# A decoder layer on eight cores: rows of maxima moved ahead on the sync queue, w2 loaded in halves, the last self-attention batch normalised on ScalarE, maxima seven steps ahead

## The chip, the cores and the metric

The kernel runs on the eight cores of one Trainium2 chip. The batch of 32 is divided, four items to a core, and the cores exchange nothing. The metric is the device time in microseconds of the slowest core. Engines are TensorE (PE in the rows, with its weight loads as PEld), VectorE (DVE), ScalarE (ACT), GpSimd (POOL) and SyncE (SP), which here only issues DMAs. Each engine runs its own list of instructions in order; semaphores make it wait for others. GpSimd issues some DMAs too.

## What is computed

Self-attention, cross-attention to a context and a quantised feed-forward part, each with a residual and a layer norm:

```python
x = _layernorm(x + _L0_attn_ref(x, Wq, Wk, Wv, Wo))          # 16 heads of 32, scores over (512 / 32) heads, causal, softmax
x = _layernorm(x + _L0_xattn_ref(x, ctx_2048, ctx_2048, gamma))
x = _layernorm(x + _L0_ffn_ref(x, w1, b1, ln_g, ln_b, w2, b2))

# cross-attention, for an item [128, 512]: 8 heads of 16 rows, the 512 columns are the positions
qk = einsum('bhdq,bhdl->bhql', qh, kh) * scale               # 512 x 512 for each head
ret = gamma * einsum('bhql,bhdl->bhdq', softmax(qk), vh)

# feed-forward: x to int8 steps by its row's maximum, w to -1, 0, 1 by its mean magnitude
h = gelu(silu(bitlinear158(x, w1, b1)))                      # 512 -> 2048
h = layer_norm(h, ln_g, ln_b)
return bitlinear158(h, w2, b2)                               # 2048 -> 512
```

An item has 128 rows of 512 floats; w1 and w2 have 4 MB each.

## The kernel before, in words

There are three stages for the four items (batches 0 to 3) of a core.

**Self-attention** (functions under `self_attention`) runs as a pipeline over steps t. Its normalised result x1 goes to DRAM (`store_x1`), and so do three bf16 parts of x1 and of the context (`store_parts`); from these parts `load_stacks(b, g)` makes the stacked operands `b_xs` and `b_cs` of cross-attention, nine DMAs for each half g of the heads. w2 and w1 pass through the four 1 MB pieces of the tile `stage` here for the sums of their magnitudes (`load_ffn`, `sum_ffn` on ScalarE). On the sync queue everything stands in one order written by hand (lines 227 to 249).

**Cross-attention** needs the maximum of every row of scores ahead of the scores themselves. So every score matrix is multiplied twice: once for the maximum (line 1090 one by one in `first`, line 1102 in pairs in `max_unit`; VectorE reduces, lines 1015 and 1028), and once with the negated maxima as two more rows of the operand (`score`, line 1132). `rows_of_maxima(b, g)` on VectorE turns 16 columns of maxima into rows, and `store_max(b, g)` (line 867, four DMAs) writes them into `b_xs`. Batch 0's 32 maxima are taken in the gaps of the last self-attention batch (`last_steps`, the calls of `first`); TensorE's loop starts when all of them are there (line 1157). The loop has 8 steps for each batch, 32 in all. A step has four scores, two pairs of maxima of the next batch (so 16 pairs, 8 steps ahead), and the products of the step before with the values (`products`, line 1117). Steps of batch 3 have no maxima; they carry `early(n)`, the start of the feed-forward part. ScalarE takes the exponentials (line 982) and copies the sums to `b_heads` (`copy_heads`; the last one, `heads(3,1)`, is copied by VectorE, line 1063). `store_heads` writes them to DRAM, `load_den` reads the denominators back as a compact tile (line 882), VectorE inverts them (`reciprocals(b)`, lines 1034 and 1038), `store_rden` writes them (line 887), and `load_x2(b)` (lines 1417, 1418, 1422) brings sums, x1 and the broadcast reciprocals. Line 1422 waits until the store of line 887 has landed.

**GpSimd** waits until the last x1 has landed in DRAM (line 1333 is its first work after that), makes `b_vT` of batch 1 (`values`, line 945), and quantises w1 and then w2, each in four pieces of 128x2048 and three passes (lines 1388, 1397, 1399). After each piece of w1 it loads the same piece of w2 into `stage` (line 1402, 1 MB). `values(3)` follows, then ln_g, ln_b and b2 as broadcasts (lines 1327 to 1329, 2.25 MB), then `residual(b)` (lines 1442 and 1444), which forms x2 of batch b from what `load_x2(b)` brought. `x2_rstd(b)` and `x2_rms(b)` are small steps of GpSimd in the middle of VectorE's `x2_tile(b)` (line 1668 to line 1699), after which x2 is quantised.

**Feed-forward**: batch 0 goes up inside the steps of batch 3, the rest in `finish()` of each engine, in an order written by hand.

## Time and profile before

| | us |
|---|---|
| median of 3 runs | 305.41 (302.21 to 305.44) |
| the profiled execution, device time | 308.03 |
| its slowest core, core 3, first to last instruction | 306.2 |
| the other seven cores | 290.8 to 300.1 |

| engine of core 3 | busy us | share of the span |
|---|---|---|
| PE | 244.8 | 80% |
| DVE | 211.7 | 69% |
| ACT | 185.8 | 61% |
| POOL | 184.3 | 60% |

The profile is of the slowest core, and all rows are of it unless another is named. A row of a timeline gives the start in us, the length in us, engine, line and operation, how many instructions were merged, and in brackets how long the engine had been idle before and what released it. A row of the queue (SPq) is a DMA's issue, not its transfer. Batch and half stand in no row; they follow from the order of the program.

### The profile page before, as it was taken

How to read it: one execution, taken by the hardware profiler on the slowest of the kernel's cores; microseconds unless marked ns; L12 is line 12 of the kernel's file. 1: busy time of each engine (PE TensorE's matmuls, PEld its weight loads, DVE VectorE, ACT ScalarE, POOL GpSimd, SP SyncE). 2: the span in 40 equal slices, each digit the busy share in tenths (PEclk: the TensorE clock that was granted, in tenths of full speed). 3: DMA queues.
4: the chain of work that ended last, by engine and by line, in shares of the span. 5: the costliest groups of instructions: out<-in, count | busy, mean ns of one | idle time of the engine just before them, and what ended most of it. 6: DMA issues, size and time to landing. Idle time of an engine off the chain costs nothing.

```text
span 306.2 us, 4046 instructions; the slowest of 8 cores (290.8 to 306.2 us)
## 1 busy us (share of the span) xinstructions
PE 244.8 (80%) x1302; PEld 116.0 (38%) x1302; DVE 211.7 (69%) x301; ACT 185.8 (61%) x371; POOL 184.3 (60%) x198
## 2 busy tenths in 40 slices
PE   0574998999986987699999799999997581974492
PEld 0452786878854532222222122222222230431250
DVE  0375575657869799778788567797332896998873
ACT  1462459588578600466676546677788979697310
POOL 4948095577932342042999699981624878785821
PEclk9998788888885677588888868899999877877988
DMA  6995104809679676016396948348222300000011
GB/s 109 332 339 213 36 0 120 295 19 328 199 153 287 202 178 186 18 47 162 69 256 182 269 161 166 111 110 305 87 86 76 93 15 1 1 2 0 0 68 68
DMA packets 18981, 40.96 MB, mean 134 GB/s; under 512 B 5904, under 2 KB 9296, under 8 KB 16784
## 3 DMA queue, kind: packets, MB, share of 16 engines
q1 hardware_dynamic: 18016, 34.16, 39.1%
q0 software_dynamic: 944, 6.55, 6.7%
...
## 4 chain that ended last, share of the span: by engine, by line
PE 40%; SPq 15%; DMA 14%; DVE 10%; POOL 10%; issue 6%; ACT 3%; POOLq 0%; DVEq 0%; ACTq 0%
PE bank L1132 7%; PE sums L1117 7%; SPq L859 6%; PE bank L607 6%; PE wide L1102 5%; DMA scratch_x_part<-a_x_part 4%; DVE b_smax L1028 3%; SPq L202 3%; DMA stage<-in_wvT 3%; PE sums L1897 3%; DMA b_den<-scratch_heads 3%; DMA scratch_heads<-b_heads 2%; PE wide L658 2%; SPq L867 1%; PE wide L667 1%
## 5 line engine op out<-in xcount | busy, mean ns | idle before, releaser
L982 ACT ACTIVATE b_prob<-bank 128x512 f32<-128x512 f32 x128 | 70.8, 601 | 49.1 <-PE bank L1132 49.0
L1028 DVE TENSOR_REDUCE b_smax<-wide 128x2 f32<-128x1024 f32 x48 | 56.3, 1218 | 16.3 <-PE wide L1102 16.3
L1132 PE MATMUL bank<-b_xs,b_cs 98*128 98x512 bf16 x128 | 48.1, 431 | 4.0 <-DMA b_xs<-b_max_rows 3.4
L1117 PE MATMUL sums<-b_prob,b_vT 128*32 128x512 f32 x256 | 38.7, 680 | 0.2 <-ACT b_heads L973 0.2
L1102 PE MATMUL wide<-b_cs,b_xs 96*128 96x512 bf16 x96 | 34.1, 442 | 2.6 <-DVE b_smax L1028 2.6
L1132 PEld LDWEIGHTS bank<-b_xs,b_cs 98*128 98x128 bf16 x128 | 10.6, 103 | 44.6 <-ACT b_prob L982 25.3
L387 ACT ACTIVATE a_prob<-wide,a_neg_max 128x128 f32<-128x128 f32 x64 | 22.6, 402 | 4.2 <-DVE a_neg_max L491 4.2
L607 PE MATMUL bank<-a_w_hi,a_xT_hi 128*128 128x512 f32 x48 | 15.6, 453 | 11.7 <-ACT a_w_hi L348 11.7
L1859 PE MATMUL wide<-c_w,c_xqT 128*128 128x512 bf16 x64 | 18.6, 446 | 4.4 <-ACT stage L1611 1.9
L1015 DVE TENSOR_REDUCE b_smax<-bank 128x1 f32<-128x512 f32 x32 | 20.2, 683 | 1.9 <-PE bank L1090 1.9
L280 POOL TENSOR_TENSOR a_q_sin<-a_q_raw,a_sin 128x256 f32<-128x256 f32 x8 | 9.1, 1156 | 17.6 <-ACT a_q_raw L355 17.6
L1102 PEld LDWEIGHTS wide<-b_cs,b_xs 96*128 96x128 bf16 x96 | 10.2, 110 | 19.0 <-issue 11.6
L491 DVE TENSOR_REDUCE a_neg_max<-wide 128x4 f32<-128x512 f32 x16 | 10.1, 684 | 10.4 <-PE wide L658 10.4
L440 ACT ACTIVATE a_magnitude<-stage 128x1024 bf16<-128x1024 f32 x16 | 16.9, 1056 | 0.6
L1090 PE MATMUL bank<-b_cs,b_xs 96*128 96x512 bf16 x32 | 15.1, 503 | 1.8 <-ACT a_v L363 1.0
L1388 POOL TENSOR_SCALAR stage<-stage,w_mean,w_neg_mean 128x2048 f32<-128x2048 f32 x8 | 16.3, 2034 | 0.2
L1397 POOL TENSOR_SCALAR stage<-stage,w_scale 128x2048 f32<-128x2048 f32 x8 | 15.9, 1982 | 0.8
L607 PE MATMUL bank<-a_w_lo,a_xT_hi 128*128 128x512 f32 x48 | 14.7, 433 | 1.4 <-DVE a_w_lo L460 1.4
L1399 POOL TENSOR_SCALAR c_w<-stage 128x2048 bf16<-128x2048 f32 x8 | 15.2, 1899 | 0.7
L607 PEld LDWEIGHTS bank<-a_w_hi,a_xT_hi 128*128 128x128 f32 x48 | 10.1, 221 | 14.6 <-issue 11.6
L387 ACT ACTIVATION_READ_ACCUMULATOR a_prob<-wide,a_neg_max 128x1 f32 x64 | 15.5, 243 | 0.0
L499 DVE TENSOR_TENSOR a_prob<-a_prob,a_rden 128x512 f32<-128x512 f32 x16 | 15.0, 936 | 0.5
...
## 6 DMA issues: line engine op xcount, KB each, us to landing
stage<-in_w2T SPq DMA_DIRECT2D x4, 1024.0 KB, 10.3
stage<-in_w1T SPq DMA_DIRECT2D x4, 1024.0 KB, 8.4
stage<-in_w2T POOLq DMA_DIRECT2D x4, 1024.0 KB, 8.3
...
```

The costliest lines, as they stand in the source:

```text
L387: last = act.activation(prob[:, j, c, :], s_ps[j][:, c * P:(c + 1) * P], ACT.Exp, bias=neg_max[:, j, c:c + 1], accum_out=den[:, j, c:c + 1])
L440: act.activation(magnitude[:, :], w_stage[:, at:at + F // 2], ACT.Abs, accum_out=w_abs[:, m, 2 * c + half:2 * c + half + 1]).then_inc(ffn_ ...
L607: last = pe.matmul(out, *products[n], start=(n == 0), stop=(n == len(products) - 1))
L859: sp.dma_start(tile[p][g][XD * band:XD * (band + n), :, :], src[:, XG * g:XG * (g + 1), :]).then_inc(stack_ld[p][g], 16)
L982: act.activation(prob[k % 8][:, :], e_ps[bank_of(UNITS * b + k)][:, :], ACT.Exp, scale=0.25).then_inc(exp_done, 1)
L1015: dve.tensor_reduce(smax[g][:, e, j, qc:qc + 1], e_ps[k % BANKS][:, :], AX.X, ALU.max, negate=True).then_inc(max_done, 1)
L1028: dve.tensor_reduce(smax[g][:, :, j, qc], m_ps[u % 2][:, :, :], AX.X, ALU.max, negate=True).then_inc(max_done, 1)
L1102: last = pe.matmul(m_ps[u % 2][:, e, :], *max_operands(b, slot, qc, e), start=True, stop=True)
L1117: last = pe.matmul(av_ps[2 * XD * h:2 * XD * (h + 1), :], vT[b % 2][:, lc, XG * g + h, :], prob[(XG * n + 2 * j + e) % 8][:, :], start=(lc ...
L1132: pe.matmul(e_ps[bank_of(UNITS * b + 2 * u + e)][:, :], cs[p][g][0:ROWS, 2 * e + j, lc * P:(lc + 1) * P], xs[p][g][0:ROWS, 2 * e + j, :], ...
L1388: pool.tensor_scalar(part, part, w_mean[:, m:m + 1], w_neg_mean[:, m:m + 1], ALU.min, ALU.max).then_inc(w_clipped, 1)
L1859: pe.matmul(h_ps[:, n, :], xqT[b % 2][:, c, :], w1[:, c, n * D:(n + 1) * D], start=(c == 0), stop=False)
```

## The change

It has these parts.

- The sync queue's order at the end of self-attention: parts of the context ahead of the w1 loads; `store_max(0, 0)` ahead of batch 1's stacks; `store_max(0, 1)` and each half of the stacks on their own.
- In the loop `store_max` comes ahead of the stacks that were in front of it, `load_den(b-1)` behind `load_cT(b+1)`, the b1 rows ahead, and `store_rden` inside `load_x2`.
- w2 is loaded in two halves of 512 KB for each piece, the second after the next piece has been clipped: eight DMAs where four were.
- The last self-attention batch is normalised on ScalarE: 16 activations of 128x128 in place of four VectorE operations of 128x512.
- Maxima are taken 14 pairs (seven steps) ahead: `first` takes 28, TensorE's loop starts after these, and step 0 of batch 3 has the last two pairs.
- The steps of self-attention's last batch are mixed with `first` in another way.
- GpSimd forms x2 of batch 1 (`residual(1)`) in `early`, ahead of `x2_rstd(0)`. VectorE's `reciprocals(2)` stands behind `early(2)`; `x2_tile(2)` moves from `finish` to step 7 of batch 3, which is ahead of the copy of `heads(3,1)`.

```diff
@@ sync, end of self-attention
-        for t in range(1, NB + 3):
+        for t in range(1, NB):
...
+        store_normalised(0)
+        load_stacks(0, 0)
+        load_stacks(0, 1)
+        load_ctx(NB - 1)
+        load_x(NB - 2)
+        store_parts(NB - 2, "c_part", c_split, c_part, cpart_st)
+        load_ffn(6)
+        load_ffn(7)
+        store_normalised(1)
+        store_parts(NB - 1, "c_part", c_split, c_part, cpart_st)
+        store_max(0, 0)
+        load_x(NB - 1)
+        load_stacks(1, 0)
+        store_normalised(NB - 2)
+        store_max(0, 1)
+        load_stacks(1, 1)
+        store_normalised(NB - 1)
@@ scalar
+        def normalise(b, j):
+
+            act.wait_ge(rden_done, 4 * b + j + 1)
+            for c in range(KC):
+                last = act.activation(prob[:, j, c, :], prob[:, j, c, :], ACT.Copy, scale=rden[:, j, c:c + 1])
+            last.then_inc(norm_done, 1)
@@ cross-attention
-    FIRST = UNITS
+    AHEAD = 14
+    FIRST = 2 * AHEAD
@@ sync, step(b) of the loop
                 store_max(b, 1)
+                if b + 1 < NB:
+                    load_stacks(b + 1, 1)
                 store_heads(b - 1, 1)
-                load_den(b - 1)
             if b + 1 < NB:
                 load_cT(b + 1)
-            if b + 2 < NB:
-                load_stacks(b + 2, 0)
+            if b > 0:
+                load_den(b - 1)
+            else:
+                weights["of"].load_b1_rows(sp)
             if b == NB - 1:
                 load_x2(b - 1, lambda: store_rden(b - 1))
             if b + 1 < NB:
                 store_max(b + 1, 0)
-            if 0 < b < NB - 1:
-                store_rden(b - 1)
-            store_heads(b, 0)
             if b + 2 < NB:
-                load_stacks(b + 2, 1)
+                load_stacks(b + 2, 0)
+            store_heads(b, 0)
             if 0 < b < NB - 1:
-                load_x2(b - 1, lambda: None)
+                load_x2(b - 1, lambda: store_rden(b - 1))
@@ gpsimd
                         weights["of"].clip(pool, b, c)
+                        if KC * b + c in range(1, KC + 1):
+                            weights["of"].load_w2(pool, KC * b + c - 1, 1)
                         weights["of"].round(pool, b, c)
@@ vector, the loop
-                if n == (KC if b == NB - 1 else KC + 1) and b > 0:
+                if n == KC + 1 and 0 < b < NB - 1:
                     reciprocals(b - 1)
...
                 if b == NB - 1:
                     early(n)
+                    if n == 2:
+                        reciprocals(b - 1)
@@ tensor, the loop
-            pe.wait_ge(max_done, maxima(1))
+            pe.wait_ge(max_done, FIRST)
@@ round() and load_w2() of the weights
-                pool.dma_start(part, t_in["w2T"][:, c * F:(c + 1) * F]).then_inc(w_ld[c], 16)
+                self.load_w2(pool, c, 0)
+
+        def load_w2(self, pool, c, half):
+
+            pool.wait_ge(w_done, c + 1)
+            cols = slice(c * F + half * F // 2, c * F + (half + 1) * F // 2)
+            pool.dma_start(stage[:, cols], t_in["w2T"][:, cols]).then_inc(w_ld[c], 16)
@@ gpsimd of the feed-forward part
         def early():
             residual(0)
+            residual(1)
@@ vector of the feed-forward part
+            elif n == 7:
+                x2_tile(2)
...
             xq_transposed(1)
-            x2_tile(2)
             rest()
```

Three places of the order matter below. First GpSimd's list from `values(3)` on, where rows that read `c_x<-c_head_rden` and `c_x<-c_x` are `residual` of the next batch. Before:

```order
L945 TENSOR_SCALAR b_vT<-b_cT_in 128x32x16
L1327 DMA c_ln_g<-in_ln_g 128x2048
L1328 DMA c_ln_b<-in_ln_b 128x2048
L1329 DMA c_b<-in_b 128x512
L1442 TENSOR_TENSOR c_x<-c_head_rden 128x512
L1444 TENSOR_TENSOR c_x<-c_x 128x512
L1451 TENSOR_SCALAR c_up_var<-c_up_mv 128x1
L1453 TENSOR_TENSOR c_up_rstd<-c_up_var,c_neg_half 128x1
```

And the same place of the changed kernel:

```order
L978 TENSOR_SCALAR b_vT<-b_cT_in 128x32x16
L1366 DMA c_ln_g<-in_ln_g 128x2048
L1367 DMA c_ln_b<-in_ln_b 128x2048
L1368 DMA c_b<-in_b 128x512
L1486 TENSOR_TENSOR c_x<-c_head_rden 128x512
L1488 TENSOR_TENSOR c_x<-c_x 128x512
L1486 TENSOR_TENSOR c_x<-c_head_rden 128x512
L1488 TENSOR_TENSOR c_x<-c_x 128x512
L1495 TENSOR_SCALAR c_up_var<-c_up_mv 128x1
```

`residual(1)` has moved ahead of the small steps of batch 0 that VectorE waits for. Second the sync queue's list late in batch 2 of the loop, from `store_max(3, 0)` to the last load of `load_x2(1)`. Before:

```order
L867 DMA b_xs<-b_max_rows 2x16x32 x4
L887 DMA scratch_rden<-b_rden 128x32
L873 DMA scratch_heads<-b_heads 128x512
L1417 DMA c_head_rden<-scratch_heads 128x1x512
L1418 DMA c_x<-scratch_x 128x512
L1422 DMA c_head_rden<-scratch_rden 128x1x512
```

And in the changed kernel:

```order
L901 DMA b_xs<-b_max_rows 2x16x32 x4
L907 DMA scratch_heads<-b_heads 128x512
L1461 DMA c_head_rden<-scratch_heads 128x1x512
L1462 DMA c_x<-scratch_x 128x512
L921 DMA scratch_rden<-b_rden 128x32
L1466 DMA c_head_rden<-scratch_rden 128x1x512
```

The store of the reciprocals of batch 1 stands three DMAs later, right ahead of the load that waits for it. Third VectorE's list around the copy of `heads(3,1)`. Before:

```order
L1034 RECIPROCAL b_rcp<-b_den 128x32
L1038 TENSOR_SCALAR b_rden<-b_rcp,b_gamma 128x32
L1063 COPY b_heads<-sums 128x512
L1707 TENSOR_SCALAR c_xqT<-bank 128x512
L1709 CAST c_undqT<-bank 3x128
L1668 BN_STATS c_up_bn<-c_x 128x6
```

And in the changed kernel, from the start of `x2_tile(2)`:

```order
L1708 BN_STATS c_up_bn<-c_x 128x6
L1711 BN_AGGR c_up_mv<-c_up_bn 128x2
L1716 TENSOR_SCALAR c_x<-c_x,c_up_mv,c_up_rstd 128x512
L1719 TENSOR_REDUCE c_up_max<-c_x 128x1
L1727 TENSOR_SCALAR c_up_top<-c_up_max,c_up_rms 128x1
L1730 RECIPROCAL c_up_inv<-c_up_top 128x1
L1732 TENSOR_SCALAR c_up_q<-c_up_inv,c_up_rms 128x1
L1739 TENSOR_SCALAR c_x_rnd<-c_x,c_up_q 128x512
L1101 COPY b_heads<-sums 128x512
L1747 TENSOR_SCALAR c_xqT<-bank 128x512
```

`x2_tile(2)`, eight operations long, was behind the copy and is now ahead of it.

## Rows read from the trace of the kernel before

**Rows 1.** Cores: span and mean granted TensorE clock.

```profile
core 1: 300.1 us, clock 0.894
core 2: 299.3 us, clock 0.836
core 3: 306.2 us, clock 0.823
core 5: 299.2 us, clock 0.902
```

**Rows 2.** Chain of work that ended last: start us, length us, what.

```profile
161.41 4.74 DMA scratch_heads<-b_heads
166.16 8.04 DMA b_den<-scratch_heads
...
233.95 0.69 DVE b_heads L1063
...
240.77 1.99 DMA scratch_rden<-b_rden
242.77 3.67 DMA c_head_rden<-scratch_rden
```

**Rows 3.** Timeline of PE: first score, a step, the delayed step, loop's end.

```profile
125.07 1.01 PE L1132 MATMUL bank<-b_xs,b_cs 98*128 98x512 bf16 x2 [3.45 <-DMA b_xs<-b_max_rows]
176.05 0.70 PE L1102 MATMUL wide<-b_cs,b_xs 96*128 96x512 bf16 x2 [2.11 <-DVE b_smax L1028]
216.26 0.40 PE L1844 MATMUL wide<-c_ident_b,c_x_rnd 128*128 128x128 bf16 x4 [0.70 <-DVE c_x_rnd L1699]
231.78 2.10 PE L1117 MATMUL sums<-b_prob,b_vT 128*32 128x512 f32 x16
```

**Rows 4.** Timeline of DVE.

```profile
117.47 5.45 DVE L1015 TENSOR_REDUCE b_smax<-bank 128x1 f32<-128x512 f32 x9
174.23 0.35 DVE L1034 RECIPROCAL b_rcp<-b_den 128x32 f32<-128x32 f32 x1 [3.16 <-DMA b_den<-scratch_heads]
201.51 0.34 DVE L1034 RECIPROCAL b_rcp<-b_den 128x32 f32<-128x32 f32 x1
217.27 0.27 DVE L1709 CAST c_undqT<-wide 3x128 fp32r<-3x128 f32 x1
219.77 0.69 DVE L1668 BATCH_NORM_STATS2 c_up_bn<-c_x 128x6 f32<-128x512 f32 x1 [2.23 <-POOL c_x L1444]
224.82 0.34 DVE L1034 RECIPROCAL b_rcp<-b_den 128x32 f32<-128x32 f32 x1
240.11 0.35 DVE L1034 RECIPROCAL b_rcp<-b_den 128x32 f32<-128x32 f32 x1
```

**Rows 5.** Timeline of POOL.

```profile
139.44 0.10 POOL L1333 MEMSET c_neg_half<- 128x1 f32 x1 [5.37 <-DMA scratch_x<-a_x]
165.66 0.58 POOL L1402 DMA_DIRECT2D stage<-in_w2T  x1 [0.30 <-POOL c_w L1399]
172.72 0.57 POOL L1402 DMA_DIRECT2D stage<-in_w2T  x1 [0.30 <-POOL c_w L1399]
175.92 0.61 POOL L945 TENSOR_SCALAR b_vT<-b_cT_in 128x512 f32<-128x512 f32 x1 [2.64 <-DMA b_cT_in<-in_ctxT]
194.77 2.04 POOL L1388 TENSOR_SCALAR stage<-stage,w_mean,w_neg_mean 128x2048 f32<-128x2048 f32 x1
201.41 0.58 POOL L1327 DMA_DIRECT2D c_ln_g<-in_ln_g  x1
212.26 0.19 POOL L1451 TENSOR_SCALAR c_up_var<-c_up_mv 128x1 f32<-128x1 f32 x1 [6.56 <-DVE c_up_mv L1671]
217.11 1.28 POOL L1442 TENSOR_TENSOR c_x<-c_head_rden 128x512 f32<-128x512 f32 x1 [0.31 <-DMA c_head_rden<-scratch_rden]
231.78 1.28 POOL L1442 TENSOR_TENSOR c_x<-c_head_rden 128x512 f32<-128x512 f32 x1 [6.27 <-DMA c_head_rden<-scratch_rden]
```

**Rows 6.** Timeline of the sync queue.

```profile
121.09 5.31 SPq L867 DMA_DIRECT2D b_xs<-b_max_rows  x8
203.10 0.33 SPq L887 DMA_DIRECT2D scratch_rden<-b_rden  x1
213.23 0.64 SPq L1422 DMA_DIRECT2D c_head_rden<-scratch_rden  x1
```

**Rows 7.** DMA issues of the core: count, KB each, median us from issue to landing.

```profile
stage<-in_w2T POOLq DMA_DIRECT2D x4, 1024.0 KB, 8.3
scratch_rden<-b_rden SPq DMA_DIRECT2D x4, 16.0 KB, 4.0
```

**Rows 8.** ACT, one exponential of self-attention and one magnitude.

```profile
90.33 0.36 ACT L387 ACTIVATE a_prob<-wide,a_neg_max 128x128 f32<-128x128 f32 x1
109.69 0.60 ACT L404 ACTIVATE a_oT_hi<-sums 128x512 fp32r<-128x512 f32 x1 [4.35 <-PE sums L680]
```

**Rows 9.** Core 6, POOL and sync queue: the same transfers around the ln_g load.

```profile
189.53 0.64 SPq L1422 DMA_DIRECT2D c_head_rden<-scratch_rden  x1
...
189.65 0.58 POOL L1327 DMA_DIRECT2D c_ln_g<-in_ln_g  x1
...
202.82 1.27 POOL L1442 TENSOR_TENSOR c_x<-c_head_rden 128x512 f32<-128x512 f32 x1 [1.85 <-DMA c_head_rden<-scratch_rden]
```

More of the change, by code:

```diff
@@ L724, in last_steps @@
             pe.wait_ge(v_done, NB)
-            first(0, 3)
-            for j in range(HPC):
-                transpose_prob(b, j)
-                first(3 + j, 4 + j)
+            first(0, 5)
+            transpose_prob(b, 0)
+            first(5, 7)
+            transpose_prob(b, 1)
             first(7, 9)
             for part in range(3):
+                out_projection(b - 1, part, 3)
                 first(9 + part, 10 + part)
-                out_projection(b - 1, part, 3)
+            transpose_prob(b, 2)
+            transpose_prob(b, 3)
             for part in range(KC):
@@ L736, in last_steps @@
             first(16, 18)
-            for part in range(3 * KC):
+            for part in range(6):
                 first(18 + part, 19 + part)
-                out_projection(b, part, 3 * KC)
-            first(18 + 3 * KC, 32)
+                out_projection(b, part, 6)
+            first(24, 28)
         for t in range(NB):
@@ L821, in late, with maxima @@
         return probs
-    def maxima(b, u=0):
-        return u if b == 0 else UNITS + PAIRS * (b - 1) + u
+    def maxima(p):
+        return 2 * p if p <= AHEAD else AHEAD + p
     def stacks_loaded(b):
@@ L1162, in tensor, with feed_forward @@
         return begin, first, main
-    return late, ones, (sync, gpsimd, scalar, vector, tensor)
-def feed_forward(nc, ctx, NB, t_in, scratch, stage, spare, w_tiles, psum, sems, out):
+    return late, ones, maxima(PAIRS * NB), (sync, gpsimd, scalar, vector, tensor)
+def feed_forward(nc, ctx, NB, t_in, scratch, stage, spare, w_tiles, psum, sems, maxima_total, out):
     N1 = F // D
@@ L1564, in finish @@
             up_scale(0)
-            x2_tile(1)
+            x2_rstd(1)
+            x2_rms(1)
+            undo_scale(1)
+            up_scale(1)
             residual(2)
```

96 lines of the change are left out of this document (46 added, 50 removed).

## The prediction

> **What bounds the kernel now.** I read the cores first [rows 1]. Cores 2 and 3 have a mean granted clock of 0.82 to 0.84, the others about 0.9, and the slowest core is core 3 at 306.2 us. The profiled execution took 308.03 us, 1.8 more than that, and 2.6 more than the median of the runs, 305.41. I work out a change of core 3's span and apply it to both.
>
> The chain of waits comes second [rows 2]. Near the end it goes through VectorE's copy of the last heads (233.95), the store of the last reciprocals (240.77) and the load that brings them back. The last reciprocals start at 240.11 [rows 4], and 66.1 us follow to the end of the span. Nothing in those 66.1 us is changed, so **the question is when the reciprocals of batch 3 start.**
>
> Third, TensorE [rows 3]. Its loop starts at 125.07, after 3.45 us of waiting for the rows of maxima. Its last products end at 233.9. The reciprocals of batches 0 and 1 stand at 174.23 and 201.51 [rows 4], one batch of eight steps apart, so an undisturbed step takes 3.41 us. One place in the loop is disturbed: VectorE waits 3.16 us for the denominators of batch 0 [rows 4], whose load took 8.04 us from its issue at 166.16 [rows 2], right behind 1 MB of w2 that GpSimd issued at 165.66 [rows 5]. TensorE then waits 2.11 us at 176.05 [rows 3]; with the wait just before it, and after a longer step, 3.85 us are lost there against steps of 3.41.
>
> Fourth, GpSimd [rows 5]. It starts when the last x1 has landed (139.44), reaches the load of ln_g at 201.41, and idles 6.56 us ahead of the small step of batch 0 at 212.26. It had waited for VectorE there, not for data. `residual(1)` starts at 217.11, as soon as its reciprocals are there. Their store was issued at 203.10, the load at 213.23 [rows 6]: the store of 16 KB took 10.1 us to land, and the load another 3.9. The median of the four stores is 4.0 [rows 7], and the last store and load took 1.99 and 3.67 [rows 2]. The slow one is that which was issued 1.7 us behind the start of ln_g, ln_b and b2, 2.25 MB.
>
> **The start of the loop.** TensorE's loop waited for 32 maxima, of which the last nine took 5.45 us, 0.60 each, to 122.92 [rows 4], and then for `store_max`, issued at 121.09 [rows 6] behind the stacks. Four singles less make 122.92 - 2.4 = 120.5, and the first rows, ready some 10 us earlier, are now stored ahead of the stacks. That is 4.5 us of gain. The sixteen activations of 128x128 are not in the trace. The nearest row is an exponential of the same shape, 0.36 us [rows 8], as an upper bound; 0.25, an estimate from the spacing of such rows, the lower one. They make 4.0 to 5.8 us, which lie in ScalarE's waits for TensorE (4.35 us at 109.69 [rows 8]). I take 0; without that cover up to 1.5 us. The pairs that replace four singles stand in steps of the loop in which VectorE has room.
>
> **The loop.** At most the 3.85 us come back. The denominators' load now stands 512 KB behind w2, not 1 MB, and is issued at about the same time, while VectorE wants them 4.5 us earlier. I can only bound it: 3.67 us [rows 2] or 8.04 after an issue at 165.5 is 169 to 173.5, against a need at 174.23 - 3.16 - 4.5 = 166.6. With the second half of batch 2's stacks, needed 4.5 us earlier too, I keep a loss d of 1 to 5 us, and take 2.
>
> **GpSimd.** The last x1 lands some 1.6 us earlier (four singles less ahead of it, 2.4, less up to 0.8 for ScalarE's part). The wait of 2.64 us for the context at 175.92 [rows 5] goes; four more DMA issues at 0.57 to 0.65 come, 2.5. So ln_g is issued at 201.41 - 1.6 - 0.1, about 199.8. The halves of w2 cost nothing else: the last load was issued at 172.72, is first used at 194.77 [rows 5], and takes 8.3 [rows 7]. Without that cover each late half would cost GpSimd what it is late.
>
> **The reciprocals of batch 1.** They start at 201.51 - 4.5 - 3.85 + d = 193.2 + d. Their store stands behind four stores of maxima, 2.7 us (5.31 for eight [rows 6]), and three DMAs of about 0.6 each: 197.7 + d. It lands 2.0 later, so the load is issued at about 199.8 + d. With d = 2 that is 2 us **behind** ln_g, as good as at the same time. How long such a load takes, core 6 shows [rows 9]: issued at 189.53, 0.12 us ahead of its ln_g at 189.65, it released GpSimd only at 202.82, 13.2 us behind ln_g's issue. On core 3 it was 217.11 - 0.31 - 201.41 = 15.4. So the reciprocals of batch 1 arrive 13.2 to 15.4 us after ln_g, whether the store or the load collides.
>
> **What is late next.** Before, that delayed only `residual(1)`; now x2_rstd(0) stands behind it on GpSimd, and with it all of `x2_tile(0)`. Residual(1) (1.28 and the like, 2.6) ends at R = 199.8 + 13.2 to 15.4 + 2.6 = 215.6 to 217.8. From there rows of before give a chain in series:
> x2_tile(0) from the small step to the last cast, 212.26 to 217.54 [rows 4, 5], 5.3; x2_tile(1), 219.77 to 224.82 [rows 4], 5.05; reciprocals(2), which now stand behind it, to `residual(2)`, 224.82 to 231.78 [rows 4, 5], 6.95; residual(2), 2.6; `x2_tile(2)`, now inside step 7, 5.05; then the copy of heads(3,1) behind it, its store, the load of the denominators, 6.16 by 233.95 to 240.11 [rows 2, 4], of which some was waiting for x2_tile(2), so 4.5 to 6.2, I take 5.2. The sum is 30.1 us: the last reciprocals start at R + 30.1 = 245.7 to 247.9 against 240.11. **That is 5.6 to 7.8 us slower.** The point from which it decides is R = 210.0; later than that loses time. TensorE's products end before: about 21.7 us behind R (transposes to end of loop were 216.26 to 233.88 [rows 3], plus 4), some 3 us ahead of the end of x2_tile(2).
>
> I take +6.7: 314.7 for a run like the profiled one, 312 beside the median.
>
> **The rivals.**
>
> B, no collision. The load may share the queues fairly, or come through ahead. Then GpSimd is at residual(1) with its data about 200 + d + 3.9, or after its own work (three issues 1.7, residual(0) 2.6), 204.1; R is 206.7 to 208.5, the last reciprocals start at 236.8 to 238.6, which is -3.3 to -1.5, and up to +1.5 with d = 5. That is 302 to 307, 304 in the middle. For it speaks the median of 4.0 us for the stores of this size [rows 7]; against it the 10.1 us of that same store and the 13.2 on core 6.
> The Trainium skill (DMA: Bandwidth & Descriptors, Queues, rings and completion order) states that each DMA engine takes turns between its queues packet by packet. By that rule a small transfer gets its turn soon beside 2.25 MB, and the time would be that of B, about 304. The 10.1 us in [rows 6] do not agree with it.
>
> C, the other side: faster. The order of the load and ln_g depends on the clock. On a core with the higher clock a batch is shorter, the reciprocals of batch 1 come 5 us or more ahead of ln_g, and GpSimd's list, not the load, sets R at 6.9 us behind ln_g's issue. If the slowest core of most executions is no longer one of low clock, the time is that of the others, whose spans are 299.2 to 300.1 now [rows 1]. I put them near 299.6, since their gain ahead of the loop is partly spent on waiting for GpSimd: 301.4. It decides when the load is issued 3 us or more ahead of ln_g. For it: the shortest run of before took 302.21, which the low-clock cores of the profiled one could not. Against it: two of three took 305.4, and core 3 had the low clock.
>
> D, the change doesn't do what it says: the denominators of batch 0 and the stacks are as late as before (d = 3.85 to 5). This is held in A and B: in A it moves nothing, since R hangs on ln_g.
>
> **How the numbers follow.** A, the forecast, 0.43: 311 to 313.2, and to 316 with the upper bounds of the copy (1.0) and of ScalarE's part (1.5). B 0.25: 302 to 307. C 0.32: 300 to 302.4. A measurement of this kernel can tell about 1%, that is 302.4 to 308.5, from no change. So faster 0.32, the same 0.25, slower 0.43. Since both signs hold weight the range is 300 to 316; the forecast's own is 310 to 316.
>
> **What would show it.** In the changed profile TensorE's first score of cross-attention at 120 to 121 says that the start is right. A recip(0) of VectorE with a wait of under 5 us bounds d. The step that decides is GpSimd's wait ahead of the second line of `residual` after ln_g: if it is 5 us or more and the reciprocals arrive over 13 us behind ln_g's issue, A holds, and TensorE's transposes of x2 of batch 0 come 4 us behind. With no wait there B or C holds; then the clocks of the cores say which. The forecast fails if the load is issued early enough, if it passes 2.25 MB undisturbed, or if VectorE had slack that this chain doesn't see.

## The result and the profile after

| | before | changed |
|---|---|---|
| median of four executions, us | 305.17 (302.21 to 305.44) | 320.15 (318.52 to 321.66) |
| profiled execution: slowest core's span | 306.2 (core 3) | 318.6 (core 6) |
| mean of the eight spans | 298.4 | 314.3 |

The ratio is 1.050, with an interval of 1.041 to 1.059: the change makes the kernel 5% slower, 15 us. The forecast was slower by 6.7, with a range up to 316. Executions come in a faster and a slower state, and a ratio with an interval compares those of the faster one alone.

The cores of the changed kernel, span and mean granted clock, to be laid beside [rows 1]:

```profile
core 0: 308.7 us, clock 0.897
core 1: 317.0 us, clock 0.879
core 3: 317.4 us, clock 0.868
core 4: 312.1 us, clock 0.898
core 6: 318.6 us, clock 0.886
```

No core of this execution has the low clock of cores 2 and 3 in [rows 1], and the shortest span, 308.7, is longer than the longest before, 306.2. So it is nothing that only a core with a low clock meets.

The chain of waits that ended last, for [rows 2]. Columns are start, length and what it is:

```profile
159.50 6.84 DMA scratch_heads<-b_heads
166.36 4.30 DMA b_den<-scratch_heads
...
206.06 9.46 DMA scratch_rden<-b_rden
215.55 3.71 DMA c_head_rden<-scratch_rden
219.32 1.27 POOL c_x L1486
```

The store and the load of batch 1's reciprocals, off the chain before, are now in it, 13.2 us together, and GpSimd's `residual(1)` follows. TensorE, for [rows 3]; in brackets how long it had been idle and what released it:

```profile
121.02 0.61 PE L1171 MATMUL bank<-b_xs,b_cs 98*128 98x512 bf16 x2 [1.86 <-DVE b_smax L1050]
146.45 0.60 PE L1171 MATMUL bank<-b_xs,b_cs 98*128 98x512 bf16 x2 [1.78 <-DMA b_xs<-b_max_rows]
153.06 0.61 PE L1141 MATMUL wide<-b_cs,b_xs 96*128 96x512 bf16 x2 [3.17 <-DMA b_cs<-scratch_c_part]
172.89 1.03 PE L1141 MATMUL wide<-b_cs,b_xs 96*128 96x512 bf16 x2 [3.79 <-DVE b_smax L1064]
213.48 1.03 PE L1171 MATMUL bank<-b_xs,b_cs 98*128 98x512 bf16 x2 [5.09 <-DMA b_xs<-b_max_rows]
226.02 0.61 PE L1885 MATMUL wide<-c_ident_b,c_x_rnd 128*128 128x128 bf16 x4 [3.90 <-DVE c_x_rnd L1739]
```

The loop starts when its 28th maximum is there, and no longer waits for stored rows. But then it has three waits up to 172.89 where [rows 3] show one, and two more near the end. The wait of 1.78 is new on every core (1.8 to 2.6 us; before at most 0.7 there), that for the stacks on seven of the eight (1.3 to 4.8). VectorE, for [rows 4]:

```profile
170.69 0.35 DVE L1072 RECIPROCAL b_rcp<-b_den 128x32 f32<-128x32 f32 x1 [3.05 <-DMA b_den<-scratch_heads]
198.80 0.31 DVE L1072 RECIPROCAL b_rcp<-b_den 128x32 f32<-128x32 f32 x1
215.40 2.50 DVE L1064 TENSOR_REDUCE b_smax<-wide 128x2 f32<-128x1024 f32 x2 [6.49 <-PE wide L1141]
218.50 0.65 DVE L1708 BATCH_NORM_STATS2 c_up_bn<-c_x 128x6 f32<-128x512 f32 x1
219.29 0.18 DVE L1711 BATCH_NORM_AGGREGATE c_up_mv<-c_up_bn 128x2 f32<-128x6 f32 x1
222.91 0.55 DVE L1716 TENSOR_SCALAR c_x<-c_x,c_up_mv,c_up_rstd 128x512 f32<-128x512 f32 x1 [3.43 <-POOL c_up_rstd L1497]
232.45 0.35 DVE L1072 RECIPROCAL b_rcp<-b_den 128x32 f32<-128x32 f32 x1
250.69 0.35 DVE L1072 RECIPROCAL b_rcp<-b_den 128x32 f32<-128x32 f32 x1 [3.40 <-DMA b_den<-scratch_heads]
```

The two pairs of maxima at 215.40 are new at this place: in the kernel before none were left in batch 3. `x2_tile(0)` starts behind them, at 218.50, 19.7 us behind the reciprocals of batch 1. GpSimd, for [rows 5], and the sync queue, for [rows 6]:

```profile
198.56 0.58 POOL L1366 DMA_DIRECT2D c_ln_g<-in_ln_g  x1
219.32 1.27 POOL L1486 TENSOR_TENSOR c_x<-c_head_rden 128x512 f32<-128x512 f32 x1 [16.49 <-DMA c_head_rden<-scratch_rden]
220.66 1.28 POOL L1488 TENSOR_TENSOR c_x<-c_x 128x512 f32<-128x512 f32 x1
222.03 0.19 POOL L1495 TENSOR_SCALAR c_up_var<-c_up_mv 128x1 f32<-128x1 f32 x1
238.39 1.27 POOL L1486 TENSOR_TENSOR c_x<-c_head_rden 128x512 f32<-128x512 f32 x1 [5.18 <-DMA c_head_rden<-scratch_rden]
```

```profile
141.92 0.59 SPq L1362 DMA_DIRECT2D c_b_rows<-c_b_hi  x1
142.56 2.71 SPq L901 DMA_DIRECT2D b_xs<-b_max_rows  x4
198.90 3.69 SPq L901 DMA_DIRECT2D b_xs<-b_max_rows  x4
206.06 0.32 SPq L921 DMA_DIRECT2D scratch_rden<-b_rden  x1
215.55 0.64 SPq L1466 DMA_DIRECT2D c_head_rden<-scratch_rden  x1
```

GpSimd stands 16.49 us at `residual(1)`. The small step of batch 0 at 222.03 had been queued behind it; its statistics had been there since 219.47, so `residual(1)`, done at 221.94, came last.

One core says little on sums, so the timelines of all eight are cut at the same five places. In this table each number is a mean in us over the cores of one profiled execution: S is the start of TensorE's loop (its first score), r0 to r3 are the starts of the four reciprocals, the last stretch runs to the end of the span. The last two columns are the time from r1 to the start of `residual(1)`, and GpSimd's wait there. e1 to e16 are the experiments below, listed here so that they can be compared.

| kernel | S | S-r0 | r0-r1 | r1-r2 | r2-r3 | r3-end | r1 to residual(1) | wait |
|---|---|---|---|---|---|---|---|---|
| before | 121.1 | 44.1 | 28.2 | 23.7 | 15.3 | 66.0 | 16.0 | 0.5 |
| changed | 119.8 | 48.3 | 27.9 | 32.7 | 18.5 | 67.2 | 19.6 | 13.7 |
| e1 | 116.3 | 48.3 | 29.1 | 28.0 | 19.1 | 67.2 | 20.4 | 0.1 |
| e2 | 120.2 | 48.6 | 28.1 | 27.6 | 20.3 | 66.4 | 12.1 | 8.3 |
| e3 | 123.0 | 45.7 | 26.4 | 30.5 | 19.2 | 66.9 | 17.4 | 11.2 |
| e4 | 123.2 | 46.7 | 26.6 | 23.8 | 17.0 | 66.2 | 15.6 | 0.0 |
| e5 | 120.2 | 46.7 | 29.8 | 30.7 | 18.5 | 67.5 | 17.6 | 11.3 |
| e6 | 122.3 | 51.7 | 29.6 | 30.1 | 19.3 | 67.4 | 16.9 | 14.1 |
| e7 | 125.4 | 47.5 | 27.5 | 32.7 | 18.9 | 67.4 | 19.6 | 14.8 |
| e8 | 120.2 | 47.6 | 28.1 | 28.5 | 17.4 | 66.5 | 20.8 | 0.0 |
| e9 | 124.7 | 46.2 | 27.0 | 25.1 | 15.1 | 66.2 | 17.4 | 1.7 |
| e10 | 119.5 | 46.4 | 34.9 | 25.8 | 17.2 | 67.3 | 18.1 | 0.0 |
| e11 | 121.7 | 49.3 | 31.6 | 25.4 | 18.6 | 67.3 | 12.1 | 9.2 |
| e12 | 124.8 | 45.9 | 31.9 | 24.1 | 15.6 | 65.9 | 16.4 | 0.0 |
| e13 | 122.4 | 47.6 | 28.7 | 26.7 | 17.8 | 66.3 | 17.3 | 2.5 |
| e14 | 122.4 | 42.7 | 27.0 | 25.0 | 16.0 | 66.8 | 17.3 | 0.5 |
| e15 | 121.4 | 46.8 | 29.4 | 27.2 | 17.5 | 66.5 | 18.1 | 2.7 |
| e16 | 121.0 | 48.9 | 28.7 | 31.6 | 18.6 | 67.0 | 18.5 | 13.9 |

From before to changed that is -1.3, +4.2, -0.3, +9.0, +3.2 and +1.2, together +16 for a mean span that grew by 15.9. The time came in at two places: 4 us ahead of r0, and **12 us between r1 and r3**. S and S-r0 differ with the clock (S-r0 is 43.0 on the six cores of before with the higher clock and 47.3 on the two with the lower), so at the higher clock alone S-r0 grew by 5.3. The stretch from r1 to r2 hardly does (23.7 on both).

### The profile page after: what moved, and what is told of

The parts are those of the page before. It is cut to its first block, busy times and chain, and to the rows that moved or that the text cites. A ratio compares the mean times of both kernels' runs of the same rounds, so it can differ in the third digit from the quotient of the medians.

```text
span 318.6 us, 4060 instructions; the slowest of 8 cores (308.7 to 318.6 us)
## 1 busy us (share of the span) xinstructions
PE 234.2 (73%) x1302; PEld 109.2 (34%) x1302; DVE 211.1 (66%) x295; ACT 188.6 (59%) x387; POOL 184.4 (58%) x202
## 4 chain that ended last, share of the span: by engine, by line
DMA 24%; PE 18%; POOL 16%; DVE 14%; SPq 12%; ACT 8%; issue 8%; POOLq 0%; DVEq 0%; ACTq 0%
DMA scratch_rden<-b_rden 5%; DVE b_smax L1064 4%; DMA c_head_rden<-scratch_rden 3%; DMA stage<-in_wvT 3%; SPq L893 3%; SPq L901 3%; DMA scratch_heads<-b_heads 3%; DMA scratch_c_part<-a_c_part 2%; PE sums L638 2%; PE wide L1900 2%; PE wide L1141 2%; DMA scratch_x_part<-a_x_part 2%; DMA b_den<-scratch_heads 2%; PE bank L1171 2%; DVE b_smax L1050 2%
## 5 line engine op out<-in xcount | busy, mean ns | idle before, releaser
L1017 ACT ACTIVATE b_prob<-bank 128x512 f32<-128x512 f32 x128 | 69.5, 600 | 60.7 <-PE bank L1171 60.6
L1064 DVE TENSOR_REDUCE b_smax<-wide 128x2 f32<-128x1024 f32 x50 | 58.8, 1219 | 20.7 <-PE wide L1141 20.5
L1171 PE MATMUL bank<-b_xs,b_cs 98*128 98x512 bf16 x128 | 45.7, 408 | 9.1 <-DMA b_xs<-b_max_rows 6.9
L1141 PE MATMUL wide<-b_cs,b_xs 96*128 96x512 bf16 x100 | 32.4, 407 | 11.0 <-DVE b_smax L1064 7.8
L1171 PEld LDWEIGHTS bank<-b_xs,b_cs 98*128 98x128 bf16 x128 | 10.2, 100 | 47.7 <-ACT b_prob L1017 20.0
L638 PE MATMUL bank<-a_w_hi,a_xT_hi 128*128 128x512 f32 x48 | 14.7, 431 | 12.7 <-ACT a_w_hi L360 10.8
L1050 DVE TENSOR_REDUCE b_smax<-bank 128x1 f32<-128x512 f32 x28 | 18.2, 683 | 8.5 <-PE bank L1128 8.5
L1900 PE MATMUL wide<-c_w,c_xqT 128*128 128x512 bf16 x64 | 19.5, 464 | 4.8 <-DVE c_undqT L1749 2.7
L1486 POOL TENSOR_TENSOR c_x<-c_head_rden 128x512 f32<-128x512 f32 x4 | 5.1, 1270 | 23.9 <-DMA c_head_rden<-scratch_rden 23.9
L1141 PEld LDWEIGHTS wide<-b_cs,b_xs 96*128 96x128 bf16 x100 | 9.3, 102 | 27.2 <-DVE b_smax L1064 11.9
L467 ACT ACTIVATE a_magnitude<-stage 128x1024 bf16<-128x1024 f32 x16 | 16.9, 1058 | 0.6
L518 DVE TENSOR_REDUCE a_neg_max<-wide 128x4 f32<-128x512 f32 x16 | 10.1, 684 | 9.2 <-PE wide L689 9.2
L638 PE MATMUL bank<-a_w_lo,a_xT_hi 128*128 128x512 f32 x48 | 13.9, 413 | 1.9 <-DVE a_w_lo L487 1.9
L1128 PE MATMUL bank<-b_cs,b_xs 96*128 96x512 bf16 x28 | 12.7, 500 | 3.4 <-DMA b_cs<-scratch_c_part 3.0
L638 PEld LDWEIGHTS bank<-a_w_hi,a_xT_hi 128*128 128x128 f32 x48 | 9.4, 206 | 15.6 <-issue 10.8
```

The costliest lines, as they stand in the source:

```text
L467: act.activation(magnitude[:, :], w_stage[:, at:at + F // 2], ACT.Abs, accum_out=w_abs[:, m, 2 * c + half:2 * c + half + 1]).then_inc(ffn_ ...
L638: last = pe.matmul(out, *products[n], start=(n == 0), stop=(n == len(products) - 1))
L1017: act.activation(prob[k % 8][:, :], e_ps[bank_of(UNITS * b + k)][:, :], ACT.Exp, scale=0.25).then_inc(exp_done, 1)
L1050: dve.tensor_reduce(smax[g][:, e, j, qc:qc + 1], e_ps[k % BANKS][:, :], AX.X, ALU.max, negate=True).then_inc(max_done, 1)
L1064: dve.tensor_reduce(smax[g][:, :, j, qc], m_ps[u % 2][:, :, :], AX.X, ALU.max, negate=True).then_inc(max_done, 1)
L1141: last = pe.matmul(m_ps[u % 2][:, e, :], *max_operands(b, slot, qc, e), start=True, stop=True)
```

## The experiments

The sixteen kernels ran in four groups of four (e1 to e4, and so on), each group beside the kernel before on one chip. The kernel before took 308.20, 308.17, 309.93 and 306.07 us there. A ratio without an interval is that of the medians of all executions. These differ in how many cores had the low clock, and such a ratio can't tell 2%; the stretches of the table say more.

**e1, residual(1) back behind x2_tile(0)'s small steps.**

```diff
         def early():
             residual(0)
-            residual(1)
...
             up_scale(0)
+            residual(1)
             x2_rstd(1)
```

> The changed kernel with residual(1) behind the small steps of batch 0 again, where it stood before. Theory 1 (the time went into x2_tile(0) waiting behind residual(1)): x2_tile(0) then lies beside the wait for the reciprocals, which still arrive near 218 us, and the chain from there is shorter by about 5 us: 315 us, with the wait of 13 to 16 us at residual(1) cut by what x2_tile(0) takes. Theory 2 (the loss is made in the loop and ahead of it, and the wait covers slack): 319 to 321, no change.

Median 323.93 (314.66 to 324.39), a ratio of 1.051. This does not decide between the theories: in the four longer executions four to eight cores had a clock of 0.80 to 0.83, which no core of the changed kernel's first four executions had. In the profiled one, 314.66, none had it, and there r1 to r3 takes 47.1 us and not 51.2, 4.1 of the 5 us of theory 1. Its loop also starts early (116.3), which the edit doesn't touch. GpSimd on core 1:

```profile
196.63 0.58 POOL L1366 DMA_DIRECT2D c_ln_g<-in_ln_g  x1
214.71 0.19 POOL L1495 TENSOR_SCALAR c_up_var<-c_up_mv 128x1 f32<-128x1 f32 x1 [13.80 <-DVE c_up_mv L1711]
219.21 1.26 POOL L1486 TENSOR_TENSOR c_x<-c_head_rden 128x512 f32<-128x512 f32 x1
```

The wait did not go, it changed its name. With `residual(1)` out of the way GpSimd waits 13.80 us for VectorE, where it waited 6.56 before [rows 5]. There are **two gates** in front of `x2_tile(0)` in the changed kernel, `residual(1)` and the late statistics, and this opens one of them.

**e2, the loads of ln_g, ln_b and b2 behind residual(1).**

```diff
-                    weights["of"].vectors(pool)
                     early()
+                    weights["of"].vectors(pool)
```

> The changed kernel with the loads of ln_g, ln_b and b2 (2.25 MB) issued behind residual(1). Theory 1 (store and load of the reciprocals collide with these loads): the store lands in 2 to 4 us and the load in 4, residual(1) starts 6 to 8 us behind the store's issue and not 13 to 15, the time falls by 7 to 9 us to 311 to 313. Theory 2 (they are slow for another reason, such as the number of small transfers on the sync queue): the store still takes 7 us or more, 319 to 321.

From r1 to residual(1) it takes 12.1 us and not 19.6. On core 3 the store lands in 3.9 us and the load in 3.7; on the other cores the store takes 4.2 to 4.6:

```profile
209.13 0.32 SPq L921 DMA_DIRECT2D scratch_rden<-b_rden  x1
213.02 0.64 SPq L1466 DMA_DIRECT2D c_head_rden<-scratch_rden  x1
```

```profile
216.67 1.28 POOL L1486 TENSOR_TENSOR c_x<-c_head_rden 128x512 f32<-128x512 f32 x1 [11.49 <-DMA c_head_rden<-scratch_rden]
219.23 0.60 POOL L1366 DMA_DIRECT2D c_ln_g<-in_ln_g  x1
```

So the collision with these 2.25 MB is shown: 7.5 us. But the median is 322.39, 1.046, and not 311 to 313. Of the 7.5 us only 5.1 are left at r2 (27.6 against 32.7), and from r2 to r3 1.8 are lost, so 3.3 remain. Moved behind, the same loads stand next to the following batch's transfers: the store of batch 2's reciprocals takes 2.8 us in the mean and not 1.6.

**e3, the kernel before with residual(1) early and nothing else.**

```diff
         def early():
             residual(0)
+            residual(1)
...
-            x2_tile(1)
+            x2_rstd(1)
+            x2_rms(1)
+            undo_scale(1)
+            up_scale(1)
```

> The kernel before with residual(1) alone moved ahead of x2_rstd(0). Theory 1: x2_tile(0) comes in series with x2_tile(1), which started at 219.77 on core 3 and would start 5.3 us later: +5 us on that core and on the others as well, 310 to 312. Theory 2: VectorE and GpSimd have slack there, 304 to 306.

319.21 us, 1.037 (1.034 to 1.040). This one moved step costs 11 us. From r1 to r2 it is 30.5 and not 23.7, from r2 to r3 19.2 and not 15.3. VectorE on core 1:

```profile
210.37 0.65 DVE L1672 BATCH_NORM_STATS2 c_up_bn<-c_x 128x6 f32<-128x512 f32 x1
221.80 0.55 DVE L1680 TENSOR_SCALAR c_x<-c_x,c_up_mv,c_up_rstd 128x512 f32<-128x512 f32 x1 [10.46 <-POOL c_up_rstd L1453]
251.02 0.35 DVE L1034 RECIPROCAL b_rcp<-b_den 128x32 f32<-128x32 f32 x1
```

The statistics of batch 0 are there at 211, and the rest of the tile starts at 221.80, 10.46 us of waiting for a small step of GpSimd that is queued behind `residual(1)`. In place of my 5 us for the series it is 10.7 between r1 and r3. The 5 us were taken from VectorE's list alone. TensorE transposes the quantised x2 of batch 0 inside its loop, and waits too; first core 1 of the kernel before, then of this one:

```profile
211.39 0.40 PE L1844 MATMUL wide<-c_ident_b,c_x_rnd 128*128 128x128 bf16 x4 [0.70 <-DVE c_x_rnd L1699]
```

```profile
224.92 0.61 PE L1848 MATMUL wide<-c_ident_b,c_x_rnd 128*128 128x128 bf16 x4 [10.08 <-DVE c_x_rnd L1703]
```

In the mean the loop ends 43.5 us behind r1 and not 32.6. The copy of heads(3,1) follows within 0.1 us in both, and the last reciprocals 6.2 and 6.4 behind the copy. So the later end of TensorE's loop makes the whole of the 10.7.

**e4, the kernel before with those loads behind residual(1).** `vectors` goes from ahead of `early()` to behind `residual(1)`, which stays behind `up_scale(0)`.

> The kernel before with the loads of ln_g, ln_b and b2 behind residual(1), which stays behind x2_tile(0). Theory 1: the reciprocals of batch 1 come up to 7 us sooner, but x2_tile(0) is ahead and ends at 217.5 on core 3, so little is won: 303 to 306. Theory 2 (the collision had already cost the kernel before): 297 to 301.

310.83 beside 308.20, a ratio of 1.009, where theory 1 had 303 to 306. Nothing is won between r1 and r2 (23.8 and 23.7): in the kernel before the collision lay beside x2_tile(0). From r2 to r3 1.7 us are lost.

**e5, the sync queue's order in the loop as before.** The removed and added lines of the loop's `step` in the change are put back.

> The changed kernel with the sync queue's order inside the loop as before (maxima behind stacks, b1 rows at the end of batch 0's step, the store of the reciprocals ahead of the heads). Mean over the cores from the loop's first score to the reciprocals of batch 0 is 44.1 us in the kernel before and 48.3 in the changed one. Theory 1 (the loop's new loss of 4 us is the sync queue's order): 44 to 45.5, and the store of batch 1's reciprocals follows them by under 2 us and not 3 to 8, so residual(1) starts 5 us sooner and the time falls by 5 to 8 us. Theory 2 (the loss is that of the halves of w2 or of seven steps): 48, and only the store comes sooner.

320.51 beside 308.17, 1.040 where the changed kernel has 1.050; its executions, 315.07 to 321.90, scatter more than that. S-r0 falls from 48.3 to 46.7, residual(1) starts 2.0 us sooner behind r1, and r1 to r3 takes 49.2 and not 51.2. These are what theory 1 says in sign, and about half or less of it in size. The store follows the reciprocals by 3.0 us and not 5.0, and residual(1) starts 15.6 us behind ln_g's issue and not 18.0.

**e6, w2 in 1 MB loads.**

```diff
-                        if KC * b + c in range(1, KC + 1):
-                            weights["of"].load_w2(pool, KC * b + c - 1, 1)
...
-            cols = slice(c * F + half * F // 2, c * F + (half + 1) * F // 2)
+            cols = slice(c * F, (c + 1) * F)
```

> The changed kernel with w2 in four loads of 1 MB. Theory 1 (the halves shorten the load of batch 0's denominators): first score to reciprocals of batch 0 grows from 48.3 to 50 or more, the time by 1 to 2 us. Theory 2 (the halves gain nothing there): 47 to 49, the time within 1 us.

325.77, 1.057. S-r0 is 51.7, with all cores at the lower clock (on such cores the kernels of e2, e11 and e16, with halves, had 49.5, 49.9 and 49.4). One wait alone on core 3 is this:

```profile
160.28 1.03 PE L1139 MATMUL wide<-b_cs,b_xs 96*128 96x512 bf16 x2 [5.49 <-DMA b_cs<-scratch_c_part]
```

So the halves are worth about 2 us in this kernel.

**e7, 32 maxima ahead of the loop and eight steps, in the changed kernel.**

```diff
-    AHEAD = 14
+    AHEAD = 16
...
-            first(18, 28)
+            first(18, 32)
```

> The changed kernel with 16 pairs ahead: 32 maxima before the loop, eight steps. Theory 1 (four singles less start the loop 2.4 us sooner, but rows of maxima come a step later and are waited for): first score 2.4 us later, the stretch to the reciprocals of batch 0 is 2 to 3 us shorter, the time within 1 us of the changed kernel. Theory 2 (the stretch has nothing to do with it): 48.3 again and the time 2 us longer.

320.73 beside 308.17, 1.033 (1.019 to 1.048), which can't be told from the changed kernel's 1.050 (1.041 to 1.059). Theory 1 holds: all cores have the lower clock here, and beside such cores of the changed kernel (e16) the loop starts 2.4 us later (125.4 and 123.0) and S-r0 is 1.9 shorter (47.5 and 49.4). What four singles give at the start is gone at r0. From r1 to r3 it takes 51.6 us, as in the changed kernel.

**e8, the changed kernel with all of the loop and the tail as before, but seven steps.** Put back are the edits of e1, e5 and e6, and reciprocals(2) and x2_tile(2) on VectorE.

> Only the parts ahead of the loop and seven steps: the changed kernel with residual(1), x2_tile(2), reciprocals(2), the sync queue's order in the loop and whole loads of w2 as before. Theory 1 (residual(1) and the loop's order cost all, the start gains): from the reciprocals of batch 1 to those of batch 3 39 to 40 us as before (51.2 in the changed kernel), the loop starts 1 to 4 us sooner than in the kernel before: 303 to 307 where that takes 306 to 308. Theory 2 (seven steps or ScalarE's part cost in the loop): 310 or more.

317.67 us, 1.028 (1.018 to 1.038): theory 1 fails, theory 2 holds. r1 to r2 takes 28.5 us with `residual(1)` out of the way. Core 6, rows of VectorE, of TensorE and of GpSimd:

```profile
216.24 2.51 DVE L1063 TENSOR_REDUCE b_smax<-wide 128x2 f32<-128x1024 f32 x2 [6.44 <-PE wide L1138]
219.34 0.65 DVE L1705 BATCH_NORM_STATS2 c_up_bn<-c_x 128x6 f32<-128x512 f32 x1
```

```profile
214.32 1.03 PE L1168 MATMUL bank<-b_xs,b_cs 98*128 98x512 bf16 x2 [4.67 <-DMA b_xs<-b_max_rows]
```

```profile
200.20 0.58 POOL L1363 DMA_DIRECT2D c_ln_g<-in_ln_g  x1
220.52 0.19 POOL L1492 TENSOR_SCALAR c_up_var<-c_up_mv 128x1 f32<-128x1 f32 x1 [16.03 <-DVE c_up_mv L1708]
```

This is the second gate where it is widest. The rows of maxima of batch 3 are stored at 200.55, 0.35 us behind ln_g's issue. Batch 3's first score waits 4.67 us for them. The last two pairs of maxima, which seven steps leave for batch 3, follow that score on TensorE, and VectorE waits 6.44 us for them. x2_tile(0) stands behind them on VectorE, and GpSimd waits 16.03 us for its statistics. The wait for the stored rows is there on three of the eight cores (1.4 to 4.7 us). On the other five the statistics are late without it: they are there 13.7 to 16.0 us behind r1, and on the cores of before 10.5 to 11.7.

**e9, e8 with 32 maxima ahead of the loop.** The edit is that of e7.

> The kernel of e8_prelude_only with 16 pairs ahead, so that of the change only the part ahead of the loop is left. Means over the cores: in e8 it was 28.5 us from the reciprocals of batch 1 to those of batch 2, in the kernel before 23.7. Theory 1 (with seven steps the last maxima of batch 3 stand ahead of x2_tile(0) on VectorE and wait for scores whose rows of maxima come a step later, behind ln_g): 23.5 to 25, and the time 5 us shorter than e8's, level with the kernel before. Theory 2 (the parts ahead of the loop make the stretch longer): 27 to 29.

310.83 beside 309.93, 1.003. r1 to r2 falls from 28.5 to 25.1 and r2 to r3 from 17.4 to 15.1, while the loop starts 4.5 us later, in part since more cores have the low clock (2.0 to 3.6 at the same clock). Theory 1 holds: seven steps cost more at the end than they gain at the start. What is left of the change here, ScalarE's normalising and the order ahead of the loop, changes the time by nothing that can be told; the two were not tried apart.

**e10 and e11, ln_g, ln_b and b2 each behind one of the first three pieces of w2,** in the kernel of e8 and in the changed one.

```diff
                         weights["of"].round(pool, b, c)
+                        if b == 1 and c < 3:
+                            weights["of"].vector(pool, c)
...
-                    weights["of"].vectors(pool)
                     early()
```

> The kernel of e8_prelude_only, seven steps kept, with ln_g, ln_b and b2 loaded one by one behind the first three pieces of w2, some 20, 14 and 8 us sooner. Theory 1 (the rows of maxima of batch 3 wait behind ln_g): TensorE's waits of 3 to 5 us near 214 go, reciprocals of batch 1 to those of batch 2 falls from 28.5 to 25 or 26 (one step longer than 23.7 stays in part), the time 2 to 4 us shorter than e8's. Theory 2 (the step alone makes it): 28.

> The changed kernel with ln_g, ln_b and b2 loaded one by one behind the first three pieces of w2. Theory 1 (the collision of the reciprocals' store and load with these 2.25 MB makes residual(1) late): residual(1) starts 11 to 13 us behind the reciprocals of batch 1 and not 19.6, and from those to the reciprocals of batch 3 it takes 43 to 45 us and not 51.2: 311 to 314 where the changed kernel takes 320. Theory 2 (series of x2_tile(0) behind residual(1) alone): 50 or more.

e10: 318.38 beside 309.93, 1.027, where e8 had 1.028. r1 to r2 falls to 25.8, as theory 1 says, and more than that is handed back between r0 and r1: 34.9 and not 28.1. There TensorE waits 6.2 us in the mean for stored rows of maxima, and 0.2 in e8. e11: 320.69, 1.035, where theory 1 had 311 to 314. From r1 to residual(1) 12.1 us as in e2, r1 to r3 44.0 and not 51.2, both as forecast, and 3.7 of these 7.2 us are lost between r0 and r1 (1.8 of waits for rows of maxima, none before the edit).

**e12, the kernel before with the same early loads.**

> The kernel before with the same early loads of ln_g, ln_b and b2. Theory 1: the store and load of batch 1's reciprocals are no longer slow, but x2_tile(0) is ahead of residual(1), so 0 to 2 us are won: 304 to 308 where before takes 306 to 308. Theory 2 (the early loads collide with the denominators and stacks of the loop): 1 to 3 us slower.

314.83 beside 309.93, 1.016: slower, by the same stretch (31.9 and not 28.2). Theory 2 holds in sign, with 4.9 us for its 1 to 3; the waits are again those for rows of maxima (4.9 us in the mean and not 2.1), not for denominators or stacks. None of the three places tried for these loads is better than that of the kernel before.

**e13, e8 with x2_tile(0) ahead of the last maxima on VectorE.**

```diff
+                if b == NB - 1 and n == 0:
+                    early(n)
                 for p in range(PAIRS * b + 2 * n + AHEAD, PAIRS * b + 2 * n + AHEAD + 2):
...
-                if b == NB - 1:
+                if b == NB - 1 and n > 0:
                     early(n)
```

> The kernel of e8_prelude_only (seven steps) with x2_tile(0) on VectorE ahead of the last two pairs of maxima in step 0 of batch 3. Theory 1 (those pairs wait for scores behind ln_g and x2_tile(0) waits behind them): from the reciprocals of batch 1 to those of batch 2 28.5 us becomes 24 to 25, and the time falls by 3 to 5 us against e8's ratio of 1.028. Theory 2 (TensorE's own waits for the rows of maxima make the loss): the stretch stays at 27 or more, or its gain comes back between batch 2 and batch 3.

310.63 beside 306.07, 1.016 (1.002 to 1.030), after e8's 1.028 (1.018 to 1.038): the intervals overlap. r1 to r2 is 26.7, between the two theories: of the 4.8 us over the kernel before, the order on VectorE is 1.8. The rest stays. TensorE's waits for the stored rows of batch 3 are part of it, on core 3:

```profile
216.79 1.03 PE L1170 MATMUL bank<-b_xs,b_cs 98*128 98x512 bf16 x2 [5.91 <-DMA b_xs<-b_max_rows]
```

**e14, the kernel before with w2 in halves; e15, e13 with halves.**

> The kernel before with w2 in halves alone. Theory 1 (batch 0's denominators wait behind half as much): the first score to the reciprocals of batch 0 falls from 43 to 47 (by clock) by 2 us, everything behind follows, 1 to 2 us faster. Theory 2 (four more issues of GpSimd make ln_g 2.5 us later and the halves meet other transfers): no change or 1 us slower.

> The kernel of e13 with w2 in halves. Theory 1: if e13 gets its 4 us and the halves 2 us, the loop's earlier start is kept and this is 1 to 3 us faster than the kernel before. Theory 2: a loss between batch 2 and 3 remains, and it is level with or slower than before.

e14: 308.44 beside 306.07, 1.008. S-r0 falls by 1.4 and r0-r1 by 1.2, as theory 1 says, and r1 to r3 grows by 2.0; nothing is gained. e15: 312.50, 1.025 (1.013 to 1.037), no better than e13. No version tried was faster than the kernel before.

**e16, the changed kernel again,** beside these.

> The changed kernel beside the others on one chip. Theory 1: the ratio to the kernel before is 1.04 to 1.06 here too, with 50 to 52 us from the reciprocals of batch 1 to those of batch 3. Theory 2 (the excess over the forecast was that chip's): 1.02 to 1.03.

321.91 beside 306.07, 1.052 (1.037 to 1.067). S-r0 48.9, r1 to r3 50.2: the 15 us are not a matter of one chip.

**The two gates side by side.** Means over the cores of the same executions, in us behind r1: when the statistics of batch 0 are there, when `residual(1)` is done, when TensorE's transposes of batch 0 start, and when its loop ends.

| kernel | statistics | residual(1) done | transposes | loop's end |
|---|---|---|---|---|
| before | 10.8 | 18.6, behind the small steps | 15.0 | 32.6 |
| changed | 15.9 | 22.2 | 26.3 | 45.8 |
| e1 | 15.5 | 23.0, behind | 19.7 | 38.9 |
| e3 | 10.9 | 20.0 | 24.1 | 43.5 |
| e7 | 10.9 | 22.2 | 26.3 | 45.9 |
| e8 | 16.1 | 23.4, behind | 20.3 | 39.6 |
| e9 | 10.9 | 20.0, behind | 15.1 | 32.8 |
| e13 | 10.1 | 19.9, behind | 20.6 | 38.3 |

Except in e13, the transposes start 4.1 to 4.2 us behind the later of what stands in front of x2_tile(0). In the changed kernel that is `residual(1)`, by 6.3 us. The late statistics cost nothing beside it (e7 has them 5.0 sooner and ends the loop at the same place); they set the time once `residual(1)` is out of the way (e1, e8).

## Why the prediction was right in sign and wrong in size

**The deciding step held.** It said that `residual(1)` would be late behind ln_g and hold up x2_rstd(0), and that this makes the kernel slower. GpSimd waits there 16.49 us on the slowest core and 13.7 in the mean, and e3 shows that this move alone costs 11 us. How late it would be is the term that failed, below: on the slowest core R was 221.9 and not 215.6 to 217.8.

**The chain behind it held.** From the end of residual(1), 221.94, to the last reciprocals, 250.69, it is 28.8 us against 30.1. TensorE's transposes of batch 0 started 4.1 us behind R, as was said. The copy of heads(3,1) to those reciprocals, set at 5.2, took 4.6 (246.09 to 250.69). TensorE's loop, set to end some 3 us ahead of x2_tile(2), ended 0.7 us ahead of the copy in the mean; in e3 it was TensorE that came last.

**The gain at the start of the loop was half of what was forecast.** 4.5 us were set. In the two profiles of the result it is 1.3 in the mean. Over all profiled executions cores of the lower clock start the loop at 124.8 with before's 32 maxima and at 123.3 with 28, those of the higher clock at 121.0 and 118.3: 1.6 and 2.6 us. That is about what four singles take, 2.4; the remaining 2.1 of the forecast, for rows stored ahead of the stacks, show nowhere. ScalarE's sixteen activations took 5.0 us on core 6, inside the 4.0 to 5.8 set for them, and TensorE waited 1.4 us for them where it had waited 2.9 for VectorE on core 3 before.

**"The pairs that replace four singles stand in steps of the loop in which VectorE has room" failed.** I gave it no price. Two of these pairs stand in front of x2_tile(0), where VectorE is waited for, and they depend on rows of maxima that pass beside ln_g. That is the second gate: 2.8% in e8, gone in e9. It was in the order on VectorE, one step of batch 3, and I had looked only at how many reductions there were, not at what is queued behind the last ones. In the changed kernel itself this gate lies behind the first and explains none of the excess over the forecast (e7); it is why moving `residual(1)` back gives back 4.1 us and not 12.

**The loss d in the loop was mis-sized.** I took 2 us, from 1 to 5, against 3.85 on core 3 before, and so a gain. From S to r1 the kernel before takes 72.2 in the mean and the changed one 76.2: the loss grew by 4 us, where it was to fall by 1.9. Beside the denominators (3.79 at 172.89, no smaller than the 2.11 of [rows 3]) two waits are new. One is 1.78 for the maxima of batch 1: their store at 142.56 stands right behind the b1 rows on the sync queue, and these behind GpSimd's first work, which prepares them. The other is 3.17 for stacks that now come behind those maxima. I had spoken of the stacks and not of the b1 rows. e5 gives back 1.6 of it, the halves are worth 2 to the good (e6).

**"The reciprocals of batch 1 arrive 13.2 to 15.4 us after ln_g, whether the store or the load collides" failed.** This is the term that made the forecast too small. It was 20.8 on the slowest core and 18.0 in the mean. The store was issued 7.3 us behind its reciprocals and not 4.5, 7.5 us behind ln_g, took 9.46, and the load's 3.71 come on top. My two bounds were of cases in which the store had been issued within 2 us of ln_g or the load had already been issued. A slow transfer that starts later ends later, and the range should have followed its start; with the store ahead of the heads again it is 15.6 in the mean (e5). On the slowest core R came 5.2 us behind the middle of my range, the chain behind it was 1.3 shorter and the end of the span 1.8 longer: together the 5.7 us between the forecast growth of 6.7 and the measured 12.4 of the slowest cores' spans.

**Rival B failed.** By the Trainium skill (DMA: Bandwidth & Descriptors, Queues, rings and completion order) the engines take turns between queues packet by packet. Here a 16 KB store took 9.46 us behind 2.25 MB and 3.9 to 4.6 without them (e2), so a quick turn is not what it got; what held it, no run here shows.

**Rival C failed.** It held that a core of the higher clock gets its reciprocals 5 us ahead of ln_g. On all eight cores of the profiled execution, with clocks of 0.868 to 0.898, GpSimd waits 8 us or more at residual(1). The reciprocals come 1.6 us ahead of ln_g in the mean, and the store stands 5.0 us behind them. On core 0 they come 6.2 ahead, the store lands in 5.3, and the load, issued 2.4 behind ln_g, takes 10.2.

**The end of the span** was taken as unchanged, 66.1; it is 67.9 on core 6, and 67.2 in the mean where it was 66.0. Nothing was tried on that 1.2 us, and its cause stays open.
